# Layer 0 feed-forward: where the value weights and side loads are issued, and down products one block later

### Which function is being tuned?

```python
# layer 0 feed-forward, x of (tokens, 256), H = 176, E = 32
scores = jax.nn.softmax(x @ gate_w.T, axis=-1)
topk_w, topk_i = jax.lax.top_k(scores, 6)
combine = zeros((T, E)).at[arange(T)[:, None], topk_i].add(topk_w)
for each expert e:
    h = jax.nn.silu(x @ wg_e) * (x @ wu_e)
    acc = acc + h @ wd_e * combine[:, e][:, None]
shared = jax.nn.silu(x @ swg) * (x @ swu) @ swd
out = acc + shared

# layer 2 attention: keys and values of the context of all 32 sequences
kv = (cond @ Wkv + bkv).reshape(1, -1, 2, H, hd)
k, v = kv[:, :, 0], kv[:, :, 1]
```

### What was edited?

The value weights, their bias and the router's weights are loaded by SyncE at the end of the attention's loads, into tiles that are allocated ahead of the attention. In the route stage SyncE issues the first weight group, layer 2's key weights and the three other groups. The side loads of 5 MB (layer 1's three weights and two of layer 3's) are issued at the start of the feed-forward stage, with layer 3's first one in front. The steps of the early side work that need them are put some blocks later. In the feed-forward the down products of block b are made behind the gate and up products of block b + 2 instead of b + 1; the silu is written into the hidden tile, which has three slots, and is multiplied there in place.

```diff
 # attention, SyncE, behind its last weight group
+sp.dma_start(env.w_v[:], a["L2_xattn_Wkv"]...[:, :, D:2 * D]).then_inc(env.values_loaded, 16)
+sp.dma_start(env.v_bias[:], a["L2_xattn_bkv"][D:2 * D]...).then_inc(env.values_loaded, 16)
+sp.dma_start(env.gateT[:], a["l0f_gateT"]...).then_inc(env.gate_loaded, 16)
 sp.wait_ge(rest_loaded, 16)
...
-MX_AT = ((0, 4, 5, 6, 7, 8), ...
-SUMS_AT, TOTALS_AT = (0, 2, 5, 16, 26, 36), (6, 28, 38)
-TERNARY_AT = (17, 12, 20, 29, 34, 40)
+MX_AT = ((3, 4, 5, 6, 7, 8), ...
+SUMS_AT, TOTALS_AT = (5, 7, 9, 16, 26, 36), (11, 28, 38)
+TERNARY_AT = (17, 13, 20, 29, 34, 40)
...
 def load(self, sp):
+    self.load_mx(sp, 0)
     for j, w in enumerate(("up", "gate")):
         sp.dma_start(env.l1f_up[...], a[f"l1f_{w}T"]...).then_inc(g["l1f_loaded"], 16)
     sp.dma_start(env.l1f_down[:], a["l1f_downT"]...).then_inc(g["l1f_loaded"], 16)
-    sp.dma_start(self.w_k[:], ...)
-    sp.dma_start(self.k_bias[:], ...)
-    self.load_mx(sp, 0)
     self.load_mx(sp, 1)
...
 # route, SyncE
-sp.dma_start(gateT[:], a["l0f_gateT"]...).then_inc(gate_loaded, 16)
-ahead.load_values(sp)
-for i in range(RING):
+load_weights(sp, 0)
+ahead.load_keys(sp)
+for i in range(1, RING):
     load_weights(sp, i)
-ahead.load(sp)
...
 # feed-forward
+HIDS = 3
+hid = st.sb("hid", [P, HIDS, T])
 # SyncE
+ahead.load(sp)
 for i in range(RING, GROUPS):
     sp.wait_ge(down_made, (i - RING + 1) * GROUP)
     load_weights(sp, i)
...
 # TensorE
 if b + 1 < NB:
     ups(b + 1)
 ahead.tensor(pe, b)
-downs(b)
+if b > 0:
+    downs(b - 1)
+# behind the loop
+downs(NB - 1)
...
 # ScalarE
-if b >= DEPTH:
-    act.wait_ge(hid_made, b - DEPTH + 1)
-nc.scalar.activation(half[0:r, s, :], ps_g[0:r, s, 0:T], ACT.Silu)
+if b >= HIDS:
+    act.wait_ge(down_made, b - HIDS + 1)
+nc.scalar.activation(hid[0:r, b % HIDS, :], ps_g[0:r, s, 0:T], ACT.Silu)
...
 # VectorE
-if b >= DEPTH:
-    dve.wait_ge(down_made, b - DEPTH + 1)
-nc.vector.tensor_tensor(half[0:r, s, :], half[0:r, s, :], ps_u[0:r, s, 0, :], ALU.mult)
+nc.vector.tensor_tensor(hid[0:r, o, :], hid[0:r, o, :], ps_u[0:r, s, 0, :], ALU.mult)
 if b < RB:
-    nc.vector.tensor_tensor(hid[:, s, :], half[:, s, :], ps_u[:, s, 1, :], ALU.mult)
+    nc.vector.tensor_tensor(hid[:, o, :], hid[:, o, :], ps_u[:, s, 1, :], ALU.mult)
```

More of the change, by code:

```diff
@@ L299, in _ @@
                         load_weights(sp, grp)
+                    sp.dma_start(env.w_v[:], a["L2_xattn_Wkv"].rearrange("(k p) o -> p k o", p=P)[:, :, D:2 * D]).then_inc(env.values_loaded, 16)
+                    with nc.allow_non_contiguous_dma(reason="two values a partition"):
+                        sp.dma_start(env.v_bias[:], a["L2_xattn_bkv"][D:2 * D].rearrange("(k p) -> p k", p=P)).then_inc(env.values_loaded, 16)
+                    sp.dma_start(env.gateT[:], a["l0f_gateT"].rearrange("(k p) e -> p k e", p=P)).then_inc(env.gate_loaded, 16)
                     sp.wait_ge(rest_loaded, 16)
@@ L625 @@
 KEYS_AT = ((1, 2, 3, 4, 5), (6, 7, 8, 9, 10), (9, 12, 13, 14, 15), (15, 17, 18, 19, 20), (21, 22, 23, 24, 25), (26, 27, 28, 29, 30), (30, 32, 33, 34, 35), (35, 37, 38, 39, 40))
-MX_AT = ((0, 4, 5, 6, 7, 8), (8, 10, 12, 13, 14, 15), (17, 18, 19, 20, 21, 22), (23, 25, 26, 27, 28, 29), (31, 32, 33, 34, 36, 37), (37, 39, 40, 41, 42, 43))
-SUMS_AT, TOTALS_AT = (0, 2, 5, 16, 26, 36), (6, 28, 38)
-TERNARY_AT = (17, 12, 20, 29, 34, 40)
+MX_AT = ((3, 4, 5, 6, 7, 8), (8, 10, 12, 13, 14, 15), (17, 18, 19, 20, 21, 22), (23, 25, 26, 27, 28, 29), (31, 32, 33, 34, 36, 37), (37, 39, 40, 41, 42, 43))
+SUMS_AT, TOTALS_AT = (5, 7, 9, 16, 26, 36), (11, 28, 38)
+TERNARY_AT = (17, 13, 20, 29, 34, 40)
 L2F_LOADS_AT, MX_LOAD_AT = (8, 20, 32), 12
@@ L648, in __init__ @@
         self.nc, self.a, self.env = nc, a, env
-        self.w_v, self.w_k, self.k_bias, self.v_bias = sb("w_v", [P, KD, D]), sb("w_k", [P, KD, D]), sb("k_bias", [P, D]), sb("v_bias", [P, KD])
+        self.w_v, self.v_bias = env.w_v, env.v_bias
+        self.w_k, self.k_bias = sb("w_k", [P, KD, D]), sb("k_bias", [P, D])
         self.stage = sb("stage", [P, 4, T_KEYS])
@@ L658, in __init__ @@
         self.sums, self.inv = sb("w_sums", [P, SUM_PIECES, 6]), sb("w_inv", [P, 6])
-        names = ("v_loaded", "k_loaded", "cleared", "l1f_loaded", "l2f_loaded0", "l2f_loaded1", "l2f_loaded2", "mx_loaded0", "mx_loaded1", "mx_loaded2", "summed", "totalled", "gamma_step",
+        names = ("k_loaded", "cleared", "l1f_loaded", "l2f_loaded0", "l2f_loaded1", "l2f_loaded2", "mx_loaded0", "mx_loaded1", "mx_loaded2", "summed", "totalled", "gamma_step",
                  "scaled", "ternary0", "ternary1", "ternary2", "ternary3", "ternary4", "ternary5", "whole", "v_made", "v_copied", "v_step", "v_shifted", "v_clipped", "v_rounded",
@@ L665, in banks, with load_keys @@
         self.ps, self.ps_t = st.ps("ps_ahead", [P, DEPTH, V_CHUNK]), st.ps("ps_turn", [P, 8, P], BF16)
-    def load_values(self, sp):
+    def load_keys(self, sp):
         a, g = self.a, self.sem
-        sp.dma_start(self.w_v[:], a["L2_xattn_Wkv"].rearrange("(k p) o -> p k o", p=P)[:, :, D:2 * D]).then_inc(g["v_loaded"], 16)
-        with self.nc.allow_non_contiguous_dma(reason="two values a partition"):
-            sp.dma_start(self.v_bias[:], a["L2_xattn_bkv"][D:2 * D].rearrange("(k p) -> p k", p=P)).then_inc(g["v_loaded"], 16)
+        sp.dma_start(self.w_k[:], a["L2_xattn_Wkv"].rearrange("(k p) o -> p k o", p=P)[:, :, 0:D]).then_inc(g["k_loaded"], 16)
+        sp.dma_start(self.k_bias[:], a["L2_xattn_bkv"][0:D].partition_broadcast(P)).then_inc(g["k_loaded"], 16)
     def load(self, sp):
@@ L679, in load @@
         sp.dma_start(env.l1f_down[:], a["l1f_downT"].rearrange("(r p) d -> p r d", p=P)).then_inc(g["l1f_loaded"], 16)
-        sp.dma_start(self.w_k[:], a["L2_xattn_Wkv"].rearrange("(k p) o -> p k o", p=P)[:, :, 0:D]).then_inc(g["k_loaded"], 16)
-        sp.dma_start(self.k_bias[:], a["L2_xattn_bkv"][0:D].partition_broadcast(P)).then_inc(g["k_loaded"], 16)
-        self.load_mx(sp, 0)
         self.load_mx(sp, 1)
@@ L730, in project_values @@
         if i == 0:
-            pe.wait_ge(self.sem["v_loaded"], 32)
+            pe.wait_ge(self.env.values_loaded, 32)
         if i >= DEPTH:
@@ L1029, in l0_ffn @@
             h = env.KT[:].rearrange("p j t -> p (j t)").bitcast(F32)[:, 0:NT * D].rearrange("p (n d) -> p n d", d=D)
-            gateT = st.sb("gateT", [P, KD, E])
+            gateT = env.gateT
             p, sel, after, eq, rest = (st.sb(s, [P, NT, E]) for s in ("p", "sel", "after", "eq", "rest"))
@@ L1037, in l0_ffn @@
             ps_values, LOTS = st.ps("ps_values", [P, DEPTH, V_CHUNK]), (range(0, 2), range(2, 3), range(3, V_CHUNKS))
-            names = ("gate_loaded", "h_made", "x_turned", "x_copied", "l_made", "step", "exp_made", "found", "one_made", "parts_made", "turned", "copied")
-            gate_loaded, h_made, x_turned, x_copied, l_made, step, exp_made, found, one_made, parts_made, turned, copied = (st.sem(s) for s in names)
+            names = ("h_made", "x_turned", "x_copied", "l_made", "step", "exp_made", "found", "one_made", "parts_made", "turned", "copied")
+            h_made, x_turned, x_copied, l_made, step, exp_made, found, one_made, parts_made, turned, copied = (st.sem(s) for s in names)
             wide = lambda v: v.unsqueeze(2).to_broadcast([P, NT, E])
@@ L1043, in _ @@
                 def _(sp):
-                    sp.dma_start(gateT[:], a["l0f_gateT"].rearrange("(k p) e -> p k e", p=P)).then_inc(gate_loaded, 16)
-                    ahead.load_values(sp)
-                    for i in range(RING):
+                    load_weights(sp, 0)
+                    ahead.load_keys(sp)
+                    for i in range(1, RING):
                         load_weights(sp, i)
-                    ahead.load(sp)
                 @block.gpsimd
@@ L1065, in _ @@
                         ahead.project_values(pe, ps_values, i)
-                    pe.wait_ge(gate_loaded, 16)
+                    pe.wait_ge(env.gate_loaded, 16)
                     pe.wait_ge(x_copied, 1)
@@ L1131, in l0_ffn @@
         with Stage(nc, "l0f") as st:
-            half, hid = (st.sb(s, [P, DEPTH, T]) for s in ("half", "hid"))
+            HIDS = 3
+            hid = st.sb("hid", [P, HIDS, T])
             ps_g, ps_u, ps_y = st.ps("ps_g", [P, DEPTH, 512]), st.ps("ps_u", [P, DEPTH, 2, T]), st.ps("ps_y", [P, NT, D])
@@ L1171, in downs @@
                         i, j = divmod(b, GROUP)
-                        r, s = rows[b], b % DEPTH
+                        r, s = rows[b], b % HIDS
                         pe.wait_ge(hid_made, b + 1)
@@ L1189, in _ @@
                         act.wait_ge(g_made, b + 1)
-                        if b >= DEPTH:
-                            act.wait_ge(hid_made, b - DEPTH + 1)
-                        nc.scalar.activation(half[0:r, s, :], ps_g[0:r, s, 0:T], ACT.Silu).then_inc(silu_made, 1)
+                        if b >= HIDS:
+                            act.wait_ge(down_made, b - HIDS + 1)
```

(14 more changed lines are left out.)

### Where does the old version spend its time?

How to read it: one execution, slowest core, us unless ns; L and a number is a source line. 1 busy time by engine, 2 the same in 40 slices (tenths; PEclk the granted TensorE clock), 3 DMA queues, 4 the chain that set the end, 5 groups by cost and what they waited for, 6 DMA issues and landing times. The chain is left out here.

```text
span 672.9 us, 9797 instructions; the slowest of 8 cores (661.3 to 672.9 us)
## 1 busy us (share of the span) xinstructions
PE 530.0 (79%) x3196; PEld 372.8 (55%) x3196; DVE 469.3 (70%) x1172; ACT 384.2 (57%) x866; POOL 51.9 (8%) x80
## 2 busy tenths in 40 slices
PE   1799899974789987999888578886887783499753
PEld 0688788862377776888676447641222222165622
DVE  4588888873259897988784761248888881837465
ACT  6588788861364468655654232258888882335321
POOL 1122222210010000000000500100000000020000
PEclk9999999987989999999999997995555555659976
DMA  8402222203963416543420208108999993200000
GB/s 263 160 1 95 95 95 94 95 0 89 314 182 98 157 48 203 165 134 95 156 81 0 80 1 270 47 1 131 166 160 154 162 160 71 72 0 1 1 0 17
DMA packets 103075, 69.25 MB, mean 103 GB/s; under 512 B 72976, under 2 KB 98672, under 8 KB 101872
## 3 DMA queue, kind: packets, MB, share of 16 engines
q1 hardware_dynamic: 103024, 68.62, 40.0%
HBM read 51.57 MB, written 0.26 MB: 77 GB/s over the span
## 5 line engine op out<-in xcount | busy, mean ns | idle before, releaser
L2073 ACT ACTIVATE l2x_r<-l2x_ps_s,l2x_shift,l2x_q_scale 128x512 int16<-128x512 f32 (+1 forms) x96 | 87.4, 918 | 16.0 <-DVE l2x_shift L2104 15.0
L2088 DVE TENSOR_REDUCE l2x_top<-l2x_ps_s 128x1 f32<-128x512 f32 (+1 forms) x96 | 79.7, 863 | 14.2 <-PE l2x_ps_s L2040 13.8
L2040 PE MATMUL l2x_ps_s<-KT,l2x_QT 64*128 64x512 bf16 x128 | 67.8, 608 | 23.4 <-ACT l2x_r L2073 21.2
L1175 PE MATMUL l0f_ps_y<-l0f_down,l0f_hid 128*128 128x256 f32 (+1 forms) x188 | 50.8, 392 | 11.5 <-DVE l0f_hid L1208 11.1
L339 PE MATMUL l0x_ps<-l0x_w_buf,KT 128*128 128x256 f32 (+1 forms) x256 | 51.0, 343 | 8.1 <-ACT KT L478 6.5
L1163 PE MATMUL l0f_ps_g<-HT,l0f_up 128*128 128x256 f32 (+1 forms) x188 | 50.0, 390 | 4.0 <-PEq L1041 4.0
L1163 PE MATMUL l0f_ps_u<-HT,l0f_up 128*128 128x256 f32 (+1 forms) x188 | 49.9, 389 | 0.0
L339 PEld LDWEIGHTS l0x_ps<-l0x_w_buf,KT 128*128 128x128 f32 x256 | 40.5, 199 | 13.0 <-issue 5.7
L1175 PEld LDWEIGHTS l0f_ps_y<-l0f_down,l0f_hid 128*128 128x128 f32 (+1 forms) x188 | 32.4, 190 | 20.1 <-DVE l0f_hid L1208 15.0
L2040 PEld LDWEIGHTS l2x_ps_s<-KT,l2x_QT 64*128 64x128 bf16 x128 | 10.4, 105 | 57.9 <-ACT l2x_r L2073 54.1
L1163 PEld LDWEIGHTS l0f_ps_g<-HT,l0f_up 128*128 128x128 f32 (+1 forms) x188 | 36.3, 194 | 9.5 <-issue 4.4
(11 more groups left out here) (451 smaller groups left out, 1171.7 us busy)
## 6 DMA issues: line engine op xcount, KB each, us to landing
l0f_up<-in_l0f_up SPq DMA_DIRECT2D x23, 512.0 KB, 4.4
l0x_w_buf<-in_l_w SPq DMA_DIRECT2D x8, 1024.0 KB, 5.9
l0f_down<-in_l0f_down SPq DMA_DIRECT2D x23, 256.0 KB, 5.5
l0x_p_buf<-in_l_p SPq DMA_DIRECT2D x8, 512.0 KB, 7.7
l3x_wo<-in_l3x_o SPq DMA_DIRECT2D x1, 2048.0 KB, 13.7
CT<-in_ctxT SPq DMA_DIRECT2D x1, 1792.0 KB, 19.9
l1f_up<-in_l1f_upT SPq DMA_DIRECT2D x1, 1024.0 KB, 10.8
l1f_up<-in_l1f_gateT SPq DMA_DIRECT2D x1, 1024.0 KB, 13.3
```

The lines of the kernel that those rows point to most:

```text
L1175: ins = nc.tensor.matmul(ps_y[:, n, :], hid[0:r, s, n * P:(n + 1) * P], down[0:r, i % RING, j, :], start=(b == 0 and n == 0), stop=(b == N ...
L2040: ins = nc.tensor.matmul(bank_of(bank, width)[:, c:c + L2_BANK], QT[rows, h // PAIR, n * P:(n + 1) * P], KT[rows, h // PAIR, first + c:fir ...
L2073: nc.scalar.activation(r[:, m % TURNS_OUT, first:first + width], bank_of(bank, width), ACT.Exp, scale=q_scale[:, n, h:h + 1], bias=shift[: ...
L2088: nc.vector.tensor_reduce(top[:, m % DEPTH, k:k + 1], bank_of(bank, width), AX.X, ALU.max).then_inc(topped, 1)
```

### How long did it take before?

| what | before |
|---|---|
| median of 3 runs (lowest to highest) | 677.83 us (674.8 to 677.9) |
| time of the profiled execution | 674.63 us |
| its span on the slowest core | 672.9 us (cores 661.3 to 672.9) |
| TensorE matmul busy | 530.0 us, 79% of the span |
| VectorE busy | 469.3 us, 70% |
| ScalarE busy | 384.2 us, 57% |
| mean granted TensorE clock, by core | 0.840 to 0.852 of full speed |
| DMA moved | 69.25 MB, mean 103 GB/s |

### What was expected?

The prediction took nearly all gains to lie on the path, since later stages follow in order: about 8.5 us in the route, 1 from warm first products and 5 from the lag, 14.5 in sum, giving 663.5 us, 8 in 10 between 657.5 and 669.5.

### Did it help?

Run time went down by 2.6%.

| what | before | after |
|---|---|---|
| median of 4 runs (lowest to highest) | 677.25 us (674.8 to 677.9) | 658.34 us (658.2 to 662.57) |
| ratio, 95% interval | | 0.974, 0.9698 to 0.9782 |
| time of the profiled execution | 674.63 us | 658.45 us |
| spans of the cores | 661.3 to 672.9 us, mean 668.2 | 650.4 to 656.4 us, mean 654.2 |
| TensorE matmul busy, slowest core | 530.0 us | 522.7 us |

A forecast was written before the change was run, and what follows sets the result against it.

The forecast's parts named there:

- The values' early start: Route start: with value weights already loaded, TensorE's value projections begin at about 159 instead of 163.53, 4.5 us earlier.
- A clock that stays up through the shorter pause: Route: eight value projections take 3.5 us instead of 6.2 if the clock stays up; half of the 2.7 counted.
- SyncE's tail: Route end: moving side loads out removes SyncE's issuing after TensorE and ScalarE are done, 2.7 us.
- Warmer first products: Feed-forward start: the first four products, 1.85 us after the pause, may run at the warm clock, gaining 1 us.
- The lag: Feed-forward: down products issued a block later fill TensorE's waits for VectorE's hidden block; 5 of 11.5 us idle counted.
- The way to no gain: Feed-forward: side loads ahead of weight group 4 cause a 9 us wait, lag wins nothing: 678 us; within 0.5% given 0.06.

### Why was the prediction right?

Forecast was 663.5 us, with 657.5 to 669.5 as the range; the kernel took 658.34, a ratio of 0.974 (0.9698 to 0.9782), 0.8 us inside the range's lower end. The main causes are two, of like size. The stage that routes the tokens became 7.3 us shorter (26.4 to 19.1, mean of the cores), because TensorE's late start and SyncE's late issues were both taken away. The feed-forward became 5.9 us shorter (181.9 to 176.0), because a set of down products now runs while VectorE makes the next hidden block. That took idle time from TensorE, 15.5 to 12.2 us, and let its granted clock fall less: it stood at 0.50, the lower of its two levels, for 3.4 us of the stage instead of 7.3.

- **The values' early start, forecast 4.5 us: right.** The first projection came 1.29 us behind the attention's add instead of 5.88, 4.6 us earlier.
- **A clock that stays up through the shorter pause, counted with 1.35 us: wrong.** The eight first projections took 6.64 us on the slowest core (5.08 to 6.75 over the cores) against 6.20 before, where later ones take 0.44 each. The pause before them fell from 5.91 to 1.33 us, but the length of the pause was not what decided. On the slowest core the granted clock fell to 0.50 half a microsecond behind the attention's last product, and on two others it had stood there since 147 us. What the traces show ahead of the fall is that the attention's last stretch has gaps itself (2.18 us before its last products after the change, 2.20 before it). The Trainium skill, "TensorE: Matmul & The Clock Gate", section "Part 1: The HAM clock gate", gives two states in its table, 1.2 and 2.4 GHz; the trace agrees, with a granted clock of 0.50 up to 165.5 us of that core's span and of 1.00 behind it.
- **SyncE's tail, its issuing of loads when all else in the route was done, 2.7 us: right.** From TensorE's last transposes in the route to the feed-forward's first product it went from 4.25 to 1.63 us, 2.6 less. The two terms add up only because both causes went, which the forecast did not say. With the side loads left in the route the early values brought 1.7 us at most (24.7 us of route), and with the values left late the moved loads brought 3.4 (23.0); both together brought 7.3. With the side loads in it, SyncE's issues alone kept the stage open until 186.40 on a core where all else was done at 177.05.
- **Warmer first products, 1 us: about 2.** With the side loads back in the route, behind a pause of 3.5 to 10.7 us, the feed-forward took 178.0 us; with them moved, behind 1.36 us, 176.0, with the same idle time (12.4 and 12.2). Four first products took 2.04 and 1.10 us. The granted clock stood at 0.50 for 4.3 of the first 25 us before the change and for none of them after it; half of that is 2.2 us (an estimate).
- **The lag, 5 us: 5.9.** Put alone into the kernel before, it brought the feed-forward from 181.9 to 176.1 us. Three slots and the silu in place without the new order left it at 184.4, against 176.0 with it, so the order is the cause. The forecast that a set of down products would shield TensorE held: waits for the hidden block went from 10.4 us with up to 4.0 at a time to 6.2 with up to 1.1, on core 4. But TensorE's idle time, all that the forecast counted, makes 3.8 us of it (15.5 to 11.7); about 1.5 came from the clock (at 0.50 for 7.3 us and for 4.4).
- **Not in the sum: the side work that was put later.** Without the lag it costs 4.4 us (186.3 against 181.9, loads in the route in both), and with it 1.9 (178.0 against 176.1). That fits the lag's 8.0 us in the changed kernel and 5.9 in the old one. The feed-forward as a whole came out as forecast, 5.9 against 6, by luck: the warm start and the lag gave 1.9 us more than counted, and this cost took 1.9.
- **The way to no gain, weight groups starved behind 5.2 MB of side loads: did not come, but narrowly.** At 157 GB/s the side loads and the next weight group were to take 38 us. On the slowest core that group had landed 24.3 us into the stage, which is about 250 GB/s for 6.0 MB (an estimate), and its first product ran at 24.8. TensorE itself sat idle for no weights in the feed-forward, and its weight loads for half a microsecond at most; ScalarE waited, for two side loads:

```profile
ACT l0f_junk L859 <- DMA l1f_down<-in_l1f_downT: 4.1, 1, 4.1
...
ACT l0f_junk L859 <- DMA l0f_stage<-in_l2f_outT: 3.0, 1, 3.0
...
PEld l0f_ps_g L1166 <- DMA l0f_down<-in_l0f_down: 0.5, 1, 0.5
```

The sum was 14.5 us, and the mean span of the cores fell by 14.0. That is closer than the terms were: the route gave 7.3 of 8.5 us, and 1.0 us came from later stages that the change does not touch, within the spread of the cores. What the sum lacked is that the slowest core sets the time: it fell by more, 672.9 to 656.4, since the cores also drew together (4.7 us from mean to slowest before, 2.2 after). The routing stage's range over the cores shrank from 4.4 to 1.7 us, the feed-forward's from 7.7 to 2.3. The profiled executions are 16.2 us apart and the medians 18.9, since the profiled execution of the kernel before was, with 674.63 us, faster than any of its four timed runs (674.8 to 677.9).

### What carries over to other kernels?

A stage that ends with a barrier ends with its last issuer too: look at when the loading engine finishes its issues, not only at when loads land, and move loads that the stage doesn't need behind the barrier. Where two chains end a stage at nearly the same time, taking out one pays little and both pay more than their sum, here 1.7, 3.4 and 7.3 us. In a loop whose TensorE waits for a short product chain of another engine, put a piece of the last block's work in front of the wait. It also made other work in the loop cheaper: the side work put later cost 4.4 us without the lag and 1.9 with it. Gaps of TensorE cost twice here: the idle time, and the products that ran at the lower clock (of the lag's 8.0 us in the changed kernel, 4.4 and about 2.4).

### What did the runs show of the hardware that was not expected?

- Issuing one 1 MB load took SyncE 0.37 us on an idle queue and 6.40 us behind 4 MB of others that had not landed (8.72 on another core); before the change a load of 256 KB took 7.07. The engine stands still for that time, and with it the barrier.
- A pause of only 1.33 us ahead of the value projections left them as slow as one of 5.91 had (5.08 to 6.75 us for eight, against 3.5 at the later pace of 0.44), while the feed-forward's first products behind a pause of 1.36 us ran at full pace (1.10 us for four). What TensorE did ahead of the pause differs: gaps in the first case, back-to-back projections in the second. That this is the reason is likely but was not tried.
- Less waiting of TensorE went with fewer falls of its clock: beyond the first 25 us of the feed-forward the granted clock stood at 0.50 for 3.0 us before the change and never with the lag alone, and for 8.1 us in the changed kernel without the lag against 3.4 with it.
- With the side loads in the route the cores differed by 6.6 us in that stage alone (20.9 to 27.6 us); with the loads behind it by 1.7.
